# A preactivation gate kernel on eight cores: the order of work at the turn between two images, and the queue that issues eight of the stores

**Profiler page.** How to read it: one execution, slowest core, us unless ns; L and a number is a source line. 1 busy time by engine, 2 the same in 40 slices (tenths; PEclk the granted TensorE clock), 3 DMA queues, 4 the chain that set the end, 5 groups by cost and what they waited for, 6 DMA issues and landing times.

```text
span 228.1 us, 2857 instructions; the slowest of 8 cores (223.5 to 228.1 us)
## 1 busy us (share of the span) xinstructions
PE 171.8 (75%) x1060; PEld 89.9 (39%) x1060; DVE 187.8 (82%) x250; ACT 105.5 (46%) x78; POOL 82.7 (36%) x99
## 2 busy tenths in 40 slices
PE   0666556652978989698989899389799999999720
PEld 0333223331535445355555454125444443544200
DVE  0487778877487999999999999974999999999940
ACT  2000000000014755554545463533799999999770
POOL 0000000000012844443535352350587778777700
PEclk9999999998599999999999999956999999999995
DMA  6999999999999949998999999404457777887788
GB/s 211 292 306 335 338 333 351 341 333 328 348 330 333 363 196 289 368 323 302 336 352 274 352 254 381 198 19 167 185 247 302 323 329 303 342 335 309 299 365 164
DMA packets 10237, 67.61 MB, mean 296 GB/s; under 512 B 1264, under 2 KB 1264, under 8 KB 2544
## 3 DMA queue, kind: packets, MB, share of 16 engines
q1 hardware_dynamic: 9936, 67.11, 83.6%
q10 hardware_dynamic: 288, 0.32, 0.6%
HBM read 33.88 MB, written 33.55 MB: 296 GB/s over the span
## 4 chain that ended last, share of the span: by engine, by line
DVE 32%; DMA 24%; PE 16%; issue 12%; ACT 11%; POOL 2%; SPq 0%; ACTq 0%; DVEq 0%
DMA ring<-x 24%; DVE bn L423 14%; DVE ring L518 7%; PE ps_s L621 6%; DVE ring L513 5%; ACT dcomp L370 5%; PE ps_w L634 5%; DVE maskb L497 4%; ACT ring L383 4%; PE ps_w L569 2%; POOL dcomp L322 1%; PE ps_h L607 1%; PE ps_f L584 1%; POOL small L316 1%; ACT dcomp L375 1%
## 5 line engine op out<-in xcount | busy, mean ns | idle before, releaser
L423 DVE BATCH_NORM_STATS2 bn<-ring 128x6 f32<-128x512 f32 x128 | 80.2, 691 | 18.7 <-DMA ring<-x 18.7
L322 POOL TENSOR_TENSOR dcomp<-dcomp,maskb 128x512 f32<-128x512 f32 x62 | 70.6, 1160 | 60.3 <-DVE maskb L497 60.3
L634 PE MATMUL ps_w<-dcomp,wout 64*128 64x512 f32 x256 | 71.5, 629 | 10.0 <-DVE ring L513 5.5
L383 ACT ACTIVATE ring<-ring,small 128x2048 f32<-128x2048 f32 x30 | 60.1, 2004 | 37.3 <-DVE ring L513 24.7
L518 DVE SCALAR_TENSOR_TENSOR ring<-ring,small,ps_w 128x1024 f32<-128x1024 f32 x43 | 54.5, 1276 | 6.3 <-PE ps_w L634 6.1
L569 PE MATMUL ps_w<-ring,par 128*64 128x256 f32 x256 | 35.5, 425 | 27.4 <-DMA ring<-x 20.5
L370 ACT ACTIVATE dcomp<-ps_s,par 128x1024 f32<-128x1024 f32 x31 | 37.0, 1195 | 7.7 <-PE ps_s L621 7.7
L621 PE MATMUL ps_s<-gates,wide 64*128 64x256 f32 x256 | 36.0, 397 | 2.9 <-ACT gates L363 0.7
L634 PEld LDWEIGHTS ps_w<-dcomp,wout 64*128 64x128 f32 x256 | 24.2, 190 | 31.4 <-POOL dcomp L322 18.2
L569 PEld LDWEIGHTS ps_w<-ring,par 128*64 128x64 f32 x256 | 18.6, 150 | 43.0 <-DMA ring<-x 27.2
L621 PEld LDWEIGHTS ps_s<-gates,wide 64*128 64x128 f32 x256 | 25.7, 190 | 23.0 <-issue 19.7
(11 more groups left out here) (44 smaller groups left out, 29.7 us busy)
## 6 DMA issues: line engine op xcount, KB each, us to landing
ring<-x SPq DMA_DIRECT2D x30, 1024.0 KB, 12.7
out<-ring SPq DMA_DIRECT2D x30, 1024.0 KB, 4.3
ring<-x SPq DMA_DIRECT2D x4, 512.0 KB, 13.0
out<-ring SPq DMA_DIRECT2D x3, 512.0 KB, 5.7
out<-ring SPq DMA_DIRECT2D x2, 256.0 KB, 6.4
par<-packed ACTq DMA_DIRECT2D x1, 283.5 KB, 10.5
par<-packed ACTq DMA_DIRECT2D x1, 32.0 KB, 6.1
```

The lines of the kernel that those rows point to most:

```text
L322: nc.gpsimd.tensor_tensor(d, d, maskb[:, g % MASKS, n], ALU.mult).then_inc(compared, 1)
L383: nc.scalar.activation(chunk(g), chunk(g), ACT.Identity, bias=bias).then_inc(out_ready, 1)
L423: last = nc.vector.bn_stats(bn[:, row:row + 2].rearrange("p r m -> p (r m)"), ring[:, g % RING, n, k].rearrange("p (r f) -> p f r", r=EVEN))
L634: last = nc.tensor.matmul(ps_w[:, n, k], wout[rows, b], dcomp[rows, g % COPIES, n], start=True, stop=True)
```

**Timings so far.**

| what | value |
|---|---|
| median of 3 runs | 228.3 us (227.37 to 229.47) |
| the profiled execution's own time | 229.88 us |
| its span, slowest core | 228.1 us |
| spans of the eight cores | 223.5 to 228.1 us |
| busy: VectorE, TensorE, ScalarE, GpSimd | 82%, 75%, 46%, 36% |
| DMA | 67.61 MB, mean 296 GB/s |

**Task.**

```python
def _se_branch(z, w1, b1, w2, b2):              # squeeze and excite
    h = relu(einsum('bcl,oc->bol', z, w1) + b1)
    return sigmoid(einsum('bol,co->bcl', h, w2) + b2)
v   = group_norm(x, G=32)                        # x: (16, 64, 256, 256) f32
zt  = _se_branch(mean(v, axis=2), ...)           # (b, c, 256)
zf  = _se_branch(mean(v, axis=3), ...)
out = einsum('bctf,oc->botf', zf[..., None] * zt[:, :, None, :], wf) + bf
d   = where(out > THRESHOLDS, out, 0.0)          # 23 thresholds
x   = x + (einsum('bktf,ck->bctf', d, wf2) + bf2) * v
```

**Patch.** Three things are done. (1) FOLDS follows UNITS more closely, and its last three folds are put at g = 12, ahead of `group_sums`. (2) At g = 13 TensorE does both halves of `gain` before `excite`, then `spread_s(15)` and `spread_rstd`; VectorE does `out_weights` before the comparison of chunk 15 instead of behind it. (3) The stores of chunks 1 to 8 are issued by ScalarE, each behind its own chunk's last addition, and SyncE issues loads 24 to 31 in a row and then the stores from chunk 9 on.

```diff
--- before.py
+++ after.py
@@ -70,12 +70,17 @@
 UNITS = [2, 2, 3, 2, 3, 2, 3, 2, 3, 2, 3, 3]
 TURN = len(UNITS) - 1
 FIRST_FOLDS = 1
-FOLDS = [1, 2, 3, 2, 3, 3, 3, 3, 3, 3, 3, 2]
-assert FIRST_UNITS + sum(UNITS) == FIRST_FOLDS + sum(FOLDS) == PIECES * CH
+FOLDS = [1, 2, 2, 3, 2, 3, 2, 3, 2, 3, 2, 3]
+LAST_FOLDS = PIECES * CH - FIRST_FOLDS - sum(FOLDS)
+assert FIRST_UNITS + sum(UNITS) == PIECES * CH and LAST_FOLDS == 3
 
 
 
 JOINED = range(1, TURN)
+
+
+
+FREEING = range(1, B * CH - RING + 1)
 
 
 
@@ -249,6 +254,14 @@
         def readies(g, n, k=0):
             return n + 1 if g == 0 else g + 2 if g < END else g + 2 + n + (n and k)
 
+        def store(eng, g):
+            b, i = divmod(g, CH)
+            whole = g - 1
+            if whole >= IN_FLIGHT:
+                eng.wait_ge(stored[whole % IN_FLIGHT], 16 * (whole // IN_FLIGHT))
+            eng.wait_ge(out_ready, readies(g, 0))
+            eng.dma_start(out_v[b, :, :, i], chunk(g)).then_inc(stored[whole % IN_FLIGHT], 16)
+
         block = ctx.enter_context(nc.Block())
 
         @block.sync
@@ -269,14 +282,6 @@
                     sp.wait_ge(loaded[whole % IN_FLIGHT], 16 * (whole // IN_FLIGHT))
                 sp.dma_start(chunk(g), x_v[b, :, :, i]).then_inc(loaded[whole % IN_FLIGHT], 16)
 
-            def store(g):
-                b, i = divmod(g, CH)
-                whole = g - 1
-                if whole >= IN_FLIGHT:
-                    sp.wait_ge(stored[whole % IN_FLIGHT], 16 * (whole // IN_FLIGHT))
-                sp.wait_ge(out_ready, readies(g, 0))
-                sp.dma_start(out_v[b, :, :, i], chunk(g)).then_inc(stored[whole % IN_FLIGHT], 16)
-
             def store_first():
                 for n in range(PIECES):
                     sp.wait_ge(out_ready, readies(0, n))
@@ -292,14 +297,10 @@
             for g in range(RING):
                 load(g)
             store_first()
-            store(1)
-            load(RING)
-            for g in range(2, CH):
-                store(g)
-                if RING + g - 1 < B * CH:
-                    load(RING + g - 1)
-            for g in range(CH, END):
-                store(g)
+            for g in range(RING, B * CH):
+                load(g)
+            for g in range(FREEING.stop, END):
+                store(sp, g)
             store_end()
 
             whole = B * CH - 2
@@ -410,6 +411,8 @@
                 if g + 2 < B * CH:
                     copy_s(g + 2)
                 add_mean(g)
+                if g in FREEING:
+                    store(act, g)
 
         @block.vector
         def _(dve):
@@ -548,6 +551,8 @@
                 if g == TURN + 2:
                     weigh(1)
                 scale(g, 1)
+                if g == TURN + 2:
+                    out_weights(1)
                 if g + 2 < B * CH:
                     compare(g + 2)
                 if g < len(UNITS):
@@ -556,8 +561,6 @@
                     total(1)
                 if g == TURN + 1:
                     relu(1)
-                if g == TURN + 2:
-                    out_weights(1)
 
         @block.tensor
         def _(pe):
@@ -661,16 +664,21 @@
                     pe.wait_ge(wout_done, 2 * WOUT)
                 gain(g, 0)
                 if g == TURN + 2:
+                    gain(g, 1)
                     excite(1)
                 if g + 2 < B * CH:
                     spread_s(g + 2)
+                if g == TURN + 2:
+                    spread_rstd(1)
+                    continue
                 if g == TURN + 1:
+                    for _ in range(LAST_FOLDS):
+                        fold(1, folds)
+                        folds += 1
                     group_sums(1)
                 gain(g, 1)
                 if g == TURN + 1:
                     squeeze(1)
-                if g == TURN + 2:
-                    spread_rstd(1)
                 if g < len(FOLDS):
                     for _ in range(FOLDS[g]):
                         fold(1, folds)
```

**Effect.** Run time went down by 0.76%.

The kernel after takes 226.64 us in the median of 20 runs (225.44 to 229.37), the kernel before 228.25 us (226.63 to 229.47) on the same chip. The ratio is 0.9924, with a 95% interval of 0.9904 to 0.9945: faster by 0.8%, where 224.7 us, 1.6% less, had been forecast. A second timing of the kernel after, beside a kernel before that took 230.4 us, gave 0.9892 (0.9858 to 0.9926).

A forecast was written before the change was run, and what follows sets the result against it. The prediction took VectorE to bound the kernel up to image 1's statistics, then TensorE's chain at the turn. Stores 0, clock 3.6, order 0 to 0.3 us either way: 228.3 - 3.6 = 224.7 us, between 222.9 and 228.2.

The forecast's parts named there:

- The clock at the turn: At the turn, three folds (2.81 us) fill TensorE's 3.91 us wait before group_sums, keeping the clock up on most cores.
- How much of it reaches the metric: Whole kernel: 4 us if the clock holds on every core, 3.6 us allowing for some that still fall.
- The 4 us per core: From 149.6 to 158.6 us, some 9 us of TensorE's work shrink to about 4.5; hand-overs take back about 0.5.
- The new order at g = 13: At g = 13, the order alone moves the same work about and gives 0 to 0.3 us either way.
- The stores on ScalarE's queue: Before the turn, moving eight stores frees loads already 3 us early; VectorE gets no faster, so 0 us.
- The slower way that was named: At the turn the clock still falls, excite waits behind a 2.08 us gain half, stores delay last loads: about 230.5 us.

**Why the prediction was wrong in size and right in direction.**

**The clock at the turn: right.** The prediction said that TensorE's wait of 3.9 us before group_sums makes the granted clock fall to 0.50, that three folds put into this wait keep it up, and that a core then gains 4 us. With the folds alone moved, the turn (from VectorE's totals to its comparison of chunk 16) took 18.4 us on a core where the clock fell and 14.5 us on five where it held: 3.9 us. The Trainium skill, page TensorE: Matmul & The Clock Gate, section "What's actually happening", says that the gate follows how busy the engine has been of late. The trace agrees: the clock fell behind the waits and came back in a stretch in which TensorE was busy all the time.

**How much of it reaches the metric: this step failed.** The prediction took 4 us for a core whose clock stays up and made it 3.6 us of the kernel's time, "allowing for some that still fall". That is how an average over cores is discounted, but the time is that of the slowest core. In the profile after, the clock held on four cores (spans 220.4 to 221.6 us) and fell on the other four, to which the slowest, at 224.9 us, belongs; there the turn took 16.1 us against 18.1 on the slowest core before, a gain of 2.0 us, where the four took 13.2. The main cause of the measured 0.8% instead of 1.6% is this fall on some cores. The folds filled 2.8 us of the wait of 3.9, but 1.2 us of it and a second wait of 1.3 us before squeeze, which the prediction does not name, were left. These two waits are equally long on the cores that held and on those that fell, so their length does not tell which core falls; what does was not found. That the fall is the cause is shown by filling both waits with four matmuls of no use: the clock held on all eight cores, their turns were 13.2 us, and the kernel took 0.9837 (0.9791 to 0.9884) of the time before, although it did more work. Beside the kernel before on the same chip, its slowest core gained 4.0 us and its mean core 2.6; for the kernel after these are 2.2 and 2.1. The two were timed on different chips, the kernel after with 0.9924 and 0.9892, and which of the two waits counts was not separated. The first part of the change by itself, the folds, which held the clock on five cores but left one with all of the fall, measured 0.9972 (0.9933 to 1.0011).

**The 4 us per core: right at the turn, too much for the span.** With the clock held on all eight cores the kernel gained 3.8 us, and the new order, which measured 1.3 us alone, is in it. An estimate from these two leaves about 2.5 us for the clock, if the parts add up. In the mean of the cores the turn became 4.1 us shorter (17.3 to 13.2), but the span only 2.6 us (226.0 to 223.4). Not every core had the whole fall before (the turn was 14.8 to 18.5 us), and 0.8 us more passed between the last scaling and the end.

**The new order at g = 13: mis-sized.** The prediction gave it 0 to 0.3 us either way, since it moves the same work about. Alone it measured 0.9943 (0.9910 to 0.9976), 1.3 us. On a core with a fallen clock the clock came back after 7 us at most, where it took 10 on five cores before: the turn was 15.3 to 16.3 us on seven of eight cores, where those five took 18.0 to 18.5. With the clock up, the order took a turn of 14.5 us (folds alone) to 13.5 (folds and order). The prediction missed both, and that VectorE's last instruction of the output weights takes 0.28 us ahead of the comparison and 1.08 us behind it, where GpSimd multiplies at the same time. That is 0.8 us of the 1.0.

**The stores on ScalarE's queue: the term of 0 us was right in this kernel only because of the new FOLDS.** The prediction said that the last load has 3 us of slack and that the loads are freed from waiting behind stores. They do not become earlier: the last were issued at 129.9 us before in the mean of the cores, and at 130.2 and 132.2 in the two profiles of the kernel after. A store took 9.0 us from issue to landing before, in the stretch from 80 to 132 us and the mean of the cores' medians, and 10.2 us after, and a load takes the place of a store that has landed. With the stores alone moved the kernel took 1.0154 (1.0080 to 1.0228) of the time before. The slack was read at VectorE, but the first user of a chunk was TensorE's fold, which ran ahead of it; the row that the 3 us were read from shows this fold's weight load waiting 0.56 us for the data even before the change. With the stores alone moved a fold waited 4.2 us for a load on one core, with a gain behind it, and VectorE stood 5.1 us for that gain. The new FOLDS stay behind VectorE's own units, and this wait is gone. Whether the queue adds to the gain or not was not settled, apart from 0.2 to 0.3 us at the turn, where ScalarE starts a copy sooner: with the stores put back the kernel took 0.9946 (0.9909 to 0.9983), the kernel after beside it 0.9892 (0.9858 to 0.9926), a difference of 0.8 us in the mean.

**The slower way that was named,** 230.5 us if the clock falls all the same and the stores delay the loads beyond their slack: the first came true on half of the cores, the second with the stores alone moved. Together they did not make the kernel slower, since a core with a fallen clock still gained about 2 us at the turn, as with the new order alone, and the folds no longer met the loads.

**What to carry to other kernels.**

Where the time is that of the slowest of several cores and an effect holds on some and fails on others, reckon with a core on which it fails: it is worth what that core gains. Here a wait that let the clock fall had to be filled nearly whole before every core held, and the waits next to it counted as candidates too. Only the look at all cores, not at the slowest alone, told whether it was enough. Slack of a load is to be read at the first instruction that uses it, on the engine that runs furthest ahead, and at what stands behind that instruction in its engine's order.

**What was not expected of the hardware.**

- The same program in one execution had the granted clock at 1.00 through the turn on four cores, at 0.50 for about 7 us on three and for 3.5 us on one, with the same waits of 1.2 and 1.3 us left in TensorE's work on each. With 0.1 and 0.2 us of wait left it was 1.00 on all eight.
- Stores of 1 MB landed later from a queue of their own: in the mean of the cores' medians 10.8 us with the stores alone moved and 10.2 us in the kernel after, against 9.0 us before and 9.6 with the stores put back, both on SyncE's queue with the loads. The cores differ by more than that (7.7 to 11.0 us before). The Trainium skill, page DMA: Bandwidth & Descriptors, section "Issuing engines are not separate DMA queues", says that transfers issued by different engines run on the same 16 DMA engines, and that issuing on several saves only the sequencer's time. The traces agree: core 2 moved 312 GB/s in the stretch from 80 to 132 us before and 307 after.
- A 128x128 tensor_scalar of VectorE took 0.28 us, and 1.08 us while GpSimd multiplied two tiles.
- In the one profile in which the clock held on all eight cores, the way from VectorE's last scaling to the end, in which the last stores land, took 8.7 us in the mean of the cores, against 7.9 in the kernel before. In the two profiles of the kernel after it took 7.7 and 8.2. That the held clock is the reason is not shown.
